# Local transformer: the first rows of each stage are loaded during the stage before it

### Which function is being tuned?

```python
def shift_tokens(t):
    a, s = jnp.split(t, 2, -1)
    s = jnp.pad(s, ((0, 0), (1, 0), (0, 0)))[:, :-1]
    return jnp.concatenate([a, s], -1)
...
for i in range(DEPTH):
    x = attn_layer(shift_tokens(x), Wqkv[i], q_scale[i], k_scale[i], Wo[i]) + x
    x = ffn_layer(shift_tokens(x), ln_g[i], ln_b[i], W1[i], b1[i], W2[i], b2[i]) + x
return x
```

### What was edited?

The buffers of the first rows (`rows` for attention, `chunk` for the gated stage) move from the stages to the set that lasts for all layers, and so do the two functions that load them. The mirror stage loads the first two tiles of rows before it ends. The attention stage loads the first two chunks from the mirror that it writes, at its tile 30, once 8 stores have landed. The gated stage loads the first two tiles of the next attention stage after its sixth chunk, once one store has landed; after the last layer too. A stage doesn't load these rows any more: TensorE's first two transposes have no wait for a load, and in the gated stage SP raises the two semaphores by hand. Each stage waits for the added loads to land before it ends.

```diff
--- before.py
+++ after.py
@@ -2127,6 +2127,20 @@
         self.gain = sb("gain", [P, 2])
         self.w2 = sb("w2", [P, FT, D])
         self.b2 = sb("b2", [P, D])
+        self.rows = sb("rows", [P, 2, D])
+        self.chunk = sb("chunk", [P, 2, TC, D])
+
+    def load_rows(self, sp, source, t, s, s_done):
+        row = t * P + (t >> 3) + 1
+        sp.dma_start(self.rows[:, s, 0:LOCAL_DH], source[bass.ds(row, P), 0:LOCAL_DH]).then_inc(s_done, 16)
+        sp.dma_start(self.rows[:, s, LOCAL_DH:D], source[bass.ds(row - 1, P), LOCAL_DH:D]).then_inc(s_done, 16)
+
+    def load_chunk(self, sp, source, c, s, s_done):
+        row = c * CH + (c >> 1) + 1
+        sp.dma_start(self.chunk[:, s, :, 0:D // 2],
+                     source[bass.ds(row, CH), 0:D // 2].rearrange("(j p) d -> p j d", p=P)).then_inc(s_done, 16)
+        sp.dma_start(self.chunk[:, s, :, D // 2:D],
+                     source[bass.ds(row - 1, CH), D // 2:D].rearrange("(j p) d -> p j d", p=P)).then_inc(s_done, 16)
 
     def load_attention(self, sp, g, layer, s_done):
         sp.dma_start(self.scales[:], g.dram["L3_ffn_scales"][bass.ds(layer, 1), :, :].rearrange("a k d -> (a k d)")
@@ -2154,7 +2168,8 @@
     with Phase(nc, "mirror") as ph:
         zero = ph.sb("zero", [BATCH, D])
         maskin = ph.sb("maskin", [P, 2, 2 * WINDOW])
-        s_zero, s_st, s_layer, s_rotary, s_scaled, s_kept = (ph.sem(n) for n in ("zero", "st", "layer", "rotary", "scaled", "kept"))
+        s_zero, s_st, s_layer, s_rotary, s_scaled, s_kept, s_rows = (
+            ph.sem(n) for n in ("zero", "st", "layer", "rotary", "scaled", "kept", "rows"))
         with nc.Block() as block:
             @block.gpsimd
             def _(pool):
@@ -2184,6 +2199,9 @@
                 for m in g.mirrors:
                     sp.dma_start(m[0:BATCH * (SEQ + 1)].rearrange("(n s) d -> n s d", s=SEQ + 1)[:, 0, :], zero[:]).then_inc(s_st, 16)
                 sp.wait_ge(s_st, 16 * (BATCH + 2))
+                for t in range(2):
+                    ly.load_rows(sp, g.mirrors[0], t, t, s_rows)
+                sp.wait_ge(s_rows, 64)
                 sp.wait_ge(s_rotary, 32)
                 sp.wait_ge(s_layer, 48)
                 ph.clear_before(sp)
@@ -2193,9 +2211,8 @@
 def local_attention(nc, g, layer):
     source, target = g.mirrors
     ly = g.layer
-    wqkv, wo, mask16, ident16, table, kept = ly.wqkv, ly.wo, ly.mask16, ly.ident16, ly.table, ly.kept
+    wqkv, wo, mask16, ident16, table, kept, slot = ly.wqkv, ly.wo, ly.mask16, ly.ident16, ly.table, ly.kept, ly.rows
     with Phase(nc, "loc") as ph:
-        slot = ph.sb("slot", [P, 2, D])
         sT = ph.sb("sT", [P, 2, P])
         rot = ph.sb("rot", [P, 4, HH, LOCAL_DH])
         part = ph.sb("part", [P, 4, HH, LOCAL_DH])
@@ -2221,7 +2238,7 @@
         p_s = [ph.ps(f"s{i}", [P, CH]) for i in range(2)]
         p_o = [ph.ps(f"o{i}", [P, CH]) for i in range(2)]
         p_x = [ph.ps(f"x{i}", [P, CH]) for i in range(2)]
-        s_layer, s_clear = ph.sem("layer"), ph.sem("clear")
+        s_layer, s_clear, s_chunk = ph.sem("layer"), ph.sem("clear"), ph.sem("chunk")
         s_slot, s_full, s_clean = ph.two("slot"), ph.two("full"), ph.two("clean")
         s_w, s_mul, s_sq, s_vc, s_add = (ph.sem(n) for n in ("w", "mul", "sq", "vc", "add"))
         s_red, s_floor, s_pow, s_kn, s_qn, s_kp = (ph.sem(n) for n in ("red", "floor", "pow", "kn", "qn", "kp"))
@@ -2269,16 +2286,9 @@
         with nc.Block() as block:
             @block.sync
             def _(sp):
-                def load(t, s):
-                    row = first_row(t)
-                    sp.dma_start(slot[:, s, 0:LOCAL_DH], source[bass.ds(row, P), 0:LOCAL_DH])\
-                      .then_inc(s_slot[s], 16)
-                    sp.dma_start(slot[:, s, LOCAL_DH:D], source[bass.ds(row - 1, P), LOCAL_DH:D])\
-                      .then_inc(s_slot[s], 16)
-
                 def next_load(t, s):
                     sp.wait_ge(s_full[1], use(1, "SH", t - 2) + 1)
-                    load(t, s)
+                    ly.load_rows(sp, source, t, s, s_slot[s])
 
                 def own(t, s):
 
@@ -2309,8 +2319,6 @@
                                  g.x_tok[:, bass.ds(t, 1), :].rearrange("p a d -> p (a d)")).then_inc(s_st, 16)
 
                 def prologue():
-                    load(0, 0)
-                    load(1, 1)
                     ly.load_ffn(sp, g, layer, s_layer)
                     next_load(2, 0)
                     next_load(3, 1)
@@ -2328,11 +2336,16 @@
                     if more(t, 2):
                         cross(t + 1, 1 - s)
                         own(t + 2, s)
+                    elif more(t, 1):
+                        sp.wait_ge(s_st, 16 * (2 * CH // P))
+                        for c in range(2):
+                            ly.load_chunk(sp, target, c, c, s_chunk)
 
                 loop(sp, prologue, body)
                 store(NT - 1)
                 sp.wait_ge(s_st, 16 * NT)
                 sp.wait_ge(s_layer, 80)
+                sp.wait_ge(s_chunk, 64)
                 ph.clear_before(sp)
 
             @block.tensor
@@ -2343,7 +2356,8 @@
                         pe.wait_ge(s_clean[b], n)
 
                 def shifted(t, s, k):
-                    pe.wait_ge(s_slot[s], (k + 1) * 32)
+                    if not isinstance(t, int) or t > 1:
+                        pe.wait_ge(s_slot[s], k * 32)
                     fill(1, "SH", t)
                     pe.transpose(p_x[1][:, 0:P], slot[:, s, :], g.ident[:]).then_inc(s_full[1], 1)
 
@@ -2736,9 +2750,8 @@
 def gated_ffn(nc, g, layer):
     target, source = g.mirrors
     ly = g.layer
-    w1, b1, gain, w2, b2 = ly.w1, ly.b1, ly.gain, ly.w2, ly.b2
+    w1, b1, gain, w2, b2, slot = ly.w1, ly.b1, ly.gain, ly.w2, ly.b2, ly.chunk
     with Phase(nc, "gff") as ph:
-        slot = ph.sb("slot", [P, 2, TC, D])
         total = ph.sb("total", [P, 2, TC])
         mean = ph.sb("mean", [P, 2, TC])
         power = ph.sb("power", [P, 2, TC])
@@ -2754,7 +2767,7 @@
         p_g = [ph.ps(f"g{i}", [P, CH]) for i in range(2)]
         p_a = [ph.ps(f"a{i}", [P, CH]) for i in range(2)]
         p_y = [ph.ps(f"y{i}", [P, CH]) for i in range(2)]
-        s_layer, s_scaled, s_slot, s_st = ph.sem("layer"), ph.sem("scaled"), ph.two("slot"), ph.sem("st")
+        s_layer, s_scaled, s_rows, s_slot, s_st = ph.sem("layer"), ph.sem("scaled"), ph.sem("rows"), ph.two("slot"), ph.sem("st")
         s_total, s_mean, s_cent, s_sq, s_power, s_var, s_rstd, s_norm = (
             ph.sem(n) for n in ("total", "mean", "cent", "sq", "power", "var", "rstd", "norm"))
         s_t, s_xn, s_g, s_gelu, s_a, s_h, s_bias, s_y, s_res = (
@@ -2776,31 +2789,28 @@
         with nc.Block() as block:
             @block.sync
             def _(sp):
-                def load(c, s):
-                    row = first_row(c)
-                    sp.dma_start(slot[:, s, :, 0:D // 2],
-                                 source[bass.ds(row, CH), 0:D // 2].rearrange("(j p) d -> p j d", p=P)).then_inc(s_slot[s], 16)
-                    sp.dma_start(slot[:, s, :, D // 2:D],
-                                 source[bass.ds(row - 1, CH), D // 2:D].rearrange("(j p) d -> p j d", p=P)).then_inc(s_slot[s], 16)
-
                 def body(c, s, more, ahead=True):
                     if ahead:
                         sp.wait_ge(s_cent, c + 1)
-                        load(c + 2, s)
+                        ly.load_chunk(sp, source, c + 2, s, s_slot[s])
                     sp.wait_ge(s_res, c + 1)
                     sp.dma_start(target[bass.ds(first_row(c), CH), :].rearrange("(j p) d -> p j d", p=P),
                                  g.x_tok[:, bass.ds(c * TC, TC), :]).then_inc(s_st, 16)
 
-                load(0, 0)
-                load(1, 1)
+                for s in range(2):
+                    sp.sem_inc(s_slot[s], 32)
                 ly.load_attention(sp, g, layer + 1, s_layer)
                 with sp.Fori(0, NCH // 2 - 1) as it:
                     for u in range(2):
                         body(it * 2 + u, u, True)
+                sp.wait_ge(s_st, 16)
+                for t in range(2):
+                    ly.load_rows(sp, target, t, t, s_rows)
                 body(NCH - 2, 0, True, ahead=False)
                 body(NCH - 1, 1, False, ahead=False)
                 sp.wait_ge(s_st, 16 * NCH)
                 sp.wait_ge(s_layer, 48)
+                sp.wait_ge(s_rows, 64)
                 ph.clear_before(sp)
 
             @block.vector
```

### What did one profiled run look like?

How to read it: one execution, slowest core, us unless ns; L and a number is a source line. 1 busy time by engine, 2 the same in 40 slices (tenths; PEclk the granted TensorE clock), 3 DMA queues, 4 the chain that set the end, 5 groups by cost and what they waited for, 6 DMA issues and landing times. The chain is left out here.

```text
span 7522.5 us, 223906 instructions
## 1 busy us (share of the span) xinstructions
PE 6083.1 (81%) x85514; PEld 4069.2 (54%) x85514; DVE 4899.4 (65%) x8518; ACT 3517.6 (47%) x5724; POOL 3068.4 (41%) x1935
## 2 busy tenths in 40 slices
PE   7999999645987786678868886887788778878885
PEld 4666666424765554445545554555456445545653
DVE  4888886354124544568747875786688668757774
ACT  4888886312334442245434543554354445534452
POOL 0000000000000001378737873785577468837772
PEclk8999998767998986889989998999999999999998
DMA  4000000000000000032222222222222222222222
GB/s 136 19 18 19 17 19 23 5 0 23 0 4 6 2 2 5 10 81 67 66 57 65 67 64 59 64 68 67 55 68 64 65 57 69 66 56 67 65 64 56
DMA packets 383168, 335.62 MB, mean 45 GB/s; under 512 B 175527, under 2 KB 270026, under 8 KB 381642
## 3 DMA queue, kind: packets, MB, share of 16 engines
q1 hardware_dynamic: 382794, 330.40, 17.5%
HBM read 79.26 MB, written 50.34 MB: 17 GB/s over the span
## 5 line engine op out<-in xcount | busy, mean ns | idle before, releaser
L2358 PE MATMUL loc_p_w<-layer_wqkv,loc_sT 128*128 128x512 f32 x2304 | 1212.5, 636 | 13.0 <-DVE loc_part L2485 12.5
L2682 POOL TENSOR_TENSOR loc_rnorm<-loc_floor,minus_half 128x16 f32<-128x16 f32 x384 | 1117.4, 2910 | 213.3 <-DVE loc_floor L2498 189.8
L2674 POOL TENSOR_TENSOR loc_rot<-loc_rot,loc_part 128x512 f32<-128x512 f32 x768 | 975.9, 1282 | 486.8 <-DVE loc_part L2485 486.6
L2483 DVE TENSOR_TENSOR loc_rot<-loc_p_w,layer_table 128x512 f32<-128x512 f32 x768 | 526.6, 686 | 669.2 <-ACT loc_square L2587 630.9
L496 DVE CUSTOM_DVE_ANT_0 att_biased<-att_p_s,time_bias 128x1024 f32<-128x1024 f32 x512 | 625.4, 1222 | 176.1 <-PE att_p_s L428 99.3
L546 ACT ACTIVATE att_probs<-att_biased,att_least 128x1024 f32<-128x1024 f32 x512 | 590.6, 1153 | 177.9 <-DVE att_least L496 168.7
L2587 ACT ACTIVATE loc_square<-loc_p_w 128x512 f32<-128x512 f32 x768 | 460.1, 599 | 448.7 <-PE loc_p_w L2358 448.7
L437 PE MATMUL att_p_t<-ident,att_probs 128*128 128x128 f32 x4096 | 564.7, 275 | 26.9 <-DVE att_pT L504 14.9
L437 PEld LDWEIGHTS att_p_t<-ident,att_probs 128*128 128x128 f32 x4096 | 468.8, 141 | 168.7 <-issue 59.3
L2358 PEld LDWEIGHTS loc_p_w<-layer_wqkv,loc_sT 128*128 128x128 f32 x2304 | 378.7, 198 | 277.8 <-ACT loc_v L2595 121.5
L2485 DVE TENSOR_TENSOR loc_part<-loc_p_w,layer_table 128x512 f32<-128x512 f32 x768 | 521.7, 679 | 0.0
(11 more groups left out here) (412 smaller groups left out, 12199.3 us busy)
## 6 DMA issues: line engine op xcount, KB each, us to landing
loc_vw<-loc_v SPq DMA_DIRECT2D x3060, 64.0 KB, 2.0
loc_slot<-mirror SPq DMA_DIRECT2D x384, 32.0 KB, 1.7
mirror<-x_tok SPq DMA_DIRECT2D x192, 64.0 KB
gff_slot<-mirror SPq DMA_DIRECT2D x96, 128.0 KB, 2.5
mirror<-x_tok SPq DMA_DIRECT2D x48, 256.0 KB, 2.3
layer_wqkv<-in_L_ffn_Wqkv SPq DMA_DIRECT2D x7, 1536.0 KB, 8.0
q_terms<-prj_parts SPq DMA_DIRECT2D x24, 384.0 KB, 3.2
att_q<-q_terms SPq DMA_DIRECT2D x64, 144.0 KB
```

The lines of the kernel that those rows point to most:

```text
L2358: pe.matmul(p_w[n % 2][:], sT[:, s, :], wqkv[:, m * CH:(m + 1) * CH], start=True, stop=True).then_inc(s_w, 1)
L2483: dve.tensor_tensor(rot[:, m], x, cos.to_broadcast([P, HH, LOCAL_DH]), ALU.mult)
L2674: pool.tensor_tensor(rot[:, m], rot[:, m], part[:, m], ALU.add).then_inc(s_add, 1)
L2682: pool.tensor_tensor(rnorm[:, half], floor_[:, half], g.minus_half[:, 0:LOCAL_HEADS], ALU.pow).then_inc(s_pow, 1)
```

### How fast was the old version?

| what | value |
|---|---|
| time, median of 3 runs | 7527.09 us (7513.84 to 7544.21) |
| the profiled execution's time, and its span | 7524.32 us, 7522.5 us |
| granted TensorE clock, mean | 0.916 |
| TensorE busy (matmul) | 6083.1 us, 81% |
| VectorE busy | 4899.4 us, 65% |
| ScalarE busy | 3517.6 us, 47% |
| GpSimd busy | 3068.4 us, 41% |
| loads of rows for attention tiles (x384) | 32 KB each, 1.7 us from issue to landing |
| loads of chunks for the gated stage (x96) | 128 KB each, 2.5 us from issue to landing |

### What happened to the run time?

Run time went down by 0.66%.

| | before | after |
|---|---|---|
| median of 8 runs each | 7521.52 us (7508.93 to 7544.21) | 7467.91 us (7452.87 to 7503.1) |
| ratio, 95% interval | | 0.9934 [0.9914, 0.9954] |
| the profiled execution's span | 7522.5 us | 7481.1 us |
| mean granted TensorE clock | 0.916 | 0.917 |

A forecast was written before the change was run, and what follows sets the result against it. Only the twelve stage starts, where engines wait for first rows, were taken to change: 25.8 us gated plus 14.5 us attention is 40.3 us, less 2 us, giving 7489 us from 7527 us, range 7470 to 7509 us.

The forecast's parts named there:

- The start of the gated stage: Six gated starts: with the chunk on chip VectorE's first reduction starts 0.3 us behind the first issue; 4.3 us each, 25.8 us.
- What stays there: Gated starts: the last store's landing and the engines' passage into the stage remain and are not saved.
- The start of attention: Attention starts: ScalarE's 1.28 us table load limits the saving to 2.57 us, five times, plus 1.60 us in first layer; 14.5 us.
- The added transfers: Near the end of the stage before: they lie beside compute with a tile or chunk still to come, counted as free.
- The way to slower: Stage tails: four early issues delay copies and stores, 1.6 us at twelve ends, while late entry eats the gain; 7546 us.
- the allowance: Whole kernel: 2 us taken off the 40.3 us gain for TensorE's clock after shorter pauses and longer entry into stages.
- late entry: Stage starts: an engine may need longer to get in than the wait showed; shares the 2 us taken off.

### Why was the prediction right?

The main cause of the measured outcome: at eleven starts and the opening of the local transformer the engines no longer wait for a load that was issued only after the stage before had ended. That is worth 42.9 of the 54.0 us that the local transformer is shorter in the traces, and with the same loads put back at the starts, all else left, the kernel took 7526.93 us against 7524.70 us before the change.

- **The start of the gated stage** was forecast to give 4.3 us, six times, 25.8 us: VectorE would start 0.3 us behind the place of the old first issue. It gave 4.5 us each, 26.97 us in all, since VectorE is through the entry at once: the first reduction stands 2.33 us after the last addition, where the first load used to be issued after 2.27 us. With the chunks alone loaded early the kernel took 7494.31 us, 31 us less (19 to 43).
- **What stays there** was said to be the store's landing and the passage. It is: the store is issued at 3830.85 us and the reduction starts at 3832.86 us, 2.01 us later. The Trainium skill, *DMA: Bandwidth & Descriptors*, section *Anatomy of one DMA — SWDGE (gpsimd) path*, puts about 2.0 us of fixed cost on a transfer issued by GpSimd, most of it until the written data are confirmed; this store of 64 KB, issued by SP, is of that size.
- **The start of attention** was forecast to give not the whole wait but 2.57 us, because ScalarE's table load of 1.28 us stands next in line; in the first layer 1.60 us. Measured were 14.48 / 5 = 2.90 us and 1.40 us, 15.9 us in all against 14.5. The limit was named rightly for five of the six starts: in the second layer the copy starts at 3933.90 us, 0.01 us after the table load ends, while the transpose was done at 3933.57 us. In the third layer the transpose itself ended 0.27 us behind the table load, and the copy started 0.30 us behind it. The 2.57 us were low because the one start that they were read from was the shortest: before the change the copy came 2.57, 3.15, 3.50, 2.78 and 3.07 us behind the end of the table load in the layers two to six. The Trainium skill, *ScalarE: Activation LUTs*, section *What ACT_TABLE_LOAD costs*, has 1283 ns for the load, which the trace confirms with 1.28 us, and adds about 1380 ns of drain for a change of set; here, on an engine that had been idle for 13.94 us, no drain shows before the copy, and the trace decides. With the rows alone loaded early the kernel took 7488.53 us, 35 us less (24 to 47), more than this half was worth by the forecast: the gated starts, whose loads stood where they always had, came out 8.8 us shorter in sum, as told in the last part.
- **The added transfers were counted as free.** With all of them kept, and every first load issued a second time at its start and waited for, the kernel took 7526.93 us against 7524.70 us, ratio 1.0005 [0.9992, 1.0019]: free to within 6 us of gain and 14 us of cost. The way to slower, in which they hold up the stages' tails, did not occur. Inside the gated stages, from first reduction to last addition, the sum was 537.1 us before and 538.5 to 540.6 us in the five profiles of edited kernels; with one profile of before it isn't known whether those 1.4 to 3.5 us are a cost.
- **The mis-sized term** is the allowance: from a sum of 40.3 us 2 us were taken off, for the clock and for late entry, which made 38 us and 7489 us. The sum itself was 2.6 us short of the traced starts (1.2 at the gated stages, 1.6 at five attention starts, less 0.2 at the opening), and there was no late entry of VectorE. Measured were 53.6 us (35 to 65) and, in a second session, 43.7 us (29 to 51); the traced 42.9 us lie in both intervals.
- **What isn't settled** is whether more than chance lies in the 11 us that the first pair of profiles shows inside the stages. The sum of the six attention stages was 3589 us before, 3575 us with the loads issued twice (no gain), 3577 us and 3556 us in two profiles of the changed kernel: it spreads by 33 us, from single executions that lie up to 25 us off their medians. The buffers' new places and the added transfers bring no more than 6 us of it, since the kernel with the loads issued twice has both. The mean granted clock was 0.914 over the 22 executions of before and 0.917 over the 14 of the changed kernel. Two thirds of that are arithmetic, since the clock was low in the pauses that were cut. At one start of each kind the pause and its mean clock were 6.84 us at 0.75 and 17.34 us at 0.59 before, 2.34 us at 1.00 and 14.45 us at 0.62 after; 6 x (0.75 x 6.84 - 1.00 x 2.34) + 5 x (0.59 x 17.34 - 0.62 x 14.45) = 23, and (0.914 x 7525 - 23) / (7525 - 42) = 0.916. The last 0.001 is worth some 6 us by the spread of the changed kernel's own executions (7452.87 us at 0.922, 7503.1 us at 0.914). Whether shorter pauses leave TensorE a better clock in the stages by so little was not isolated.

### What carries over to other kernels?

At a border that all engines cross together, look for the one load that is issued behind it though its data were ready long before, and give it a buffer that outlives the border: its worth is the time from the old issue to the first use, times the number of borders. Before counting the whole wait, look for what stands next at each start, here a table load of 1.28 us on another engine; and read all the starts, since the one that was read here gave 2.57 us where the five had 3.01 us on average. When the gain is smaller than the spread of the stages, cut the trace at the borders and sum the pieces: wherever the loads stood in the same place, the sums over the starts repeated to within a microsecond here, but for the gated starts with the rows alone early, while the spans differed by tens.

### What did the runs show that was not expected?

The same four chunk loads at the start of the gated stage took, in the first layer, 3.13 us from first issue to first use where only the rows were loaded early, and 4.57 us and 4.34 us in the kernel before and in the one with both loads twice; over six starts that is worth 8.8 us. In those two kernels one of SP's issues behind the first two, the third, fourth or fifth, takes 1.18 to 2.15 us at each of the six starts; with only the rows early, none of the first seven takes over 0.51 us. At the first start of the kernel before it is the fourth:

```profile
3821.49 1.41 SPq L2783 DMA_DIRECT2D gff_slot<-mirror  x1
```

In the second layer it is the load behind the four:

```profile
4532.90 0.40 SPq L2781 DMA_DIRECT2D gff_slot<-mirror  x1
...
4534.44 0.51 SPq L2783 DMA_DIRECT2D gff_slot<-mirror  x1
4535.15 1.51 SPq L2132 DMA_DIRECT2D layer_scales<-in_L_ffn_scales  x1
...
4537.77 0.69 DVE L2810 TENSOR_REDUCE gff_total<-gff_slot 128x4 f32<-128x512 f32 x1 [6.86 <-DMA gff_slot<-mirror]
```

The traces show what lies beside it: a packet of a queue whose kind the profile calls "instruction". By queue (packets, MB, share of the 16 engines), the packets between the last addition and the first reduction (3817.69 to 3824.53 us) of the kernel before are

```profile
q1 hardware_dynamic: 2264, 0.61, 39.3%
q8 instruction: 1, 0.02, 1.0%
```

and in the kernel with only the rows early (3820.99 to 3826.40 us)

```profile
q1 hardware_dynamic: 1931, 0.51, 40.5%
```

At all twelve gated starts of the kernel before and of the one with both loads twice there is one such packet of 16 KB. It starts 3.3 to 4.4 us behind the last addition and takes 0.96 to 1.69 us. At the six starts of the kernel with only the rows early there is none. Over the local transformer (3205 to 7380 us) in all six traces, 509 of the 561 issues of SP that take over 1 us overlap an instruction packet, and 795 of the 22168 that take at most 0.6 us.

So an issue of SP can be over a microsecond longer and a load land late beside it, and both go with an instruction packet, which falls into these starts in two of the kernels and outside them in the others. That the packet is the cause wasn't tried: no run moved it alone. A load that is issued early has no part in it: in the three profiles with the chunks on chip the six gated starts were 2.33 to 2.35 us and held no such packet, where before they ran from 6.34 to 7.15 us.
